# Decoder layer with routed experts on one core: the last stage in plain token order

**Profile.** The page is one execution under the profiler, slowest core; times in us unless marked ns, Lnnn a source line. Parts: engine busy times, 40 slices in busy tenths (PEclk is TensorE's granted clock), DMA queues, the critical chain, the costliest instruction groups (busy, mean ns, idle before and its releaser), DMA issues. The chain is left out here.

```text
span 292.2 us, 10292 instructions
## 1 busy us (share of the span) xinstructions
PE 247.6 (85%) x3184; PEld 196.9 (67%) x3200; DVE 204.1 (70%) x775; ACT 182.3 (62%) x532; POOL 156.6 (54%) x193
## 2 busy tenths in 40 slices
PE   5979999999999999999898987757999999999000
PEld 5756766666766767766576764646998999999000
DVE  5477877777777778898898977766896466664061
ACT  2368787878776666858667586545565666666000
POOL 7688644444453133137584564564687655455261
PEclk9999999999999999999999999999999999999755
DMA  6996300000004453332533332012233222220292
GB/s 156 271 345 187 130 1 0 0 0 0 10 16 112 134 151 87 99 81 91 159 108 100 98 98 82 24 50 69 65 97 107 79 67 64 64 63 28 63 254 63
DMA packets 26140, 26.84 MB, mean 92 GB/s; under 512 B 7585, under 2 KB 19541, under 8 KB 26100
## 3 DMA queue, kind: packets, MB, share of 16 engines
q1 hardware_dynamic: 22166, 20.71, 25.4%
q0 software_dynamic: 2304, 3.98, 3.9%
q10 hardware_dynamic: 1630, 1.65, 2.0%
HBM read 19.27 MB, written 7.78 MB: 93 GB/s over the span
## 5 line engine op out<-in xcount | busy, mean ns | idle before, releaser
L1179 POOL DMA_INDIRECT expert_slots<-rows,slot x32 | 32.1, 1004 | 29.2 <-DVE slot L1024 18.6
L1301 POOL DMA_INDIRECT expert_out<-outrow,dest x35 | 34.8, 994 | 22.8 <-DVE weight L1135 14.4
L764 ACT ACTIVATE probs<-shifted 128x448 f32<-128x448 f32 x64 | 36.9, 577 | 15.7 <-DVE shifted L879 15.1
L562 PE MATMUL ps<-early,probs 128*128 128x128 f32 x256 | 40.5, 281 | 2.5 <-ACT probs L764 2.1
L874 DVE TENSOR_REDUCE top<-ps 128x16 f32<-128x896 f32 x32 | 34.9, 1090 | 8.6 <-PE ps L554 8.4
L879 DVE TENSOR_TENSOR shifted<-ps,top 128x448 f32<-128x448 f32 x64 | 39.4, 618 | 2.0 <-DVE top L874 0.2
L848 ACT ACTIVATE hidt<-ps,w_now 128x128 f32<-128x128 f32 x140 | 40.1, 376 | 0.1
L769 ACT COPY pt<-ps 128x512 f32<-128x512 f32 x64 | 37.4, 585 | 3.9 <-PE ps L562 0.8
L726 PE MATMUL ps<-xgt,w_now 128*128 128x128 f32 x280 | 38.0, 279 | 0.7 <-ACT xgt L842 0.4
L1255 POOL TENSOR_TENSOR rstd<-vareps,neghalf 128x1 f32<-128x1 f32 x32 | 17.8, 556 | 37.9 <-DVE vareps L936 36.8
L744 PE MATMUL ps<-w,hidt 128*128 x280 | 37.5, 277 | 0.0
(11 more groups left out here) (181 smaller groups left out, 521.0 us busy)
## 6 DMA issues: line engine op xcount, KB each, us to landing
kbd<-key_blocks SPq DMA_DIRECT2D x16, 448.0 KB, 3.4
w<-in_w SPq DMA_DIRECT2D x1, 2048.0 KB, 9.3
later_rows<-expert_slots SPq DMA_DIRECT2D x25, 65.0 KB, 1.8
context<-in_ctx SPq DMA_DIRECT2D x32, 28.0 KB
key_blocks<-y SPq DMA_DIRECT2D x2, 448.0 KB, 2.9
key_blocks<-qkt SPq DMA_DIRECT2D x32, 28.0 KB
y<-expert_out SPq DMA_DIRECT2D x4, 224.0 KB
y<-expert_out ACTq DMA_DIRECT2D x4, 224.0 KB
```

The costliest lines, as they stand in the source:

```text
L562: last = nc.tensor.transpose(bank(PT_BANK, m * P, (m + 1) * P), probs[:, h, 2 * m:2 * m + 2, :].rearrange("p h k -> p (h k)"), ident)
L764: nc.scalar.activation(probs[:, h, :, 0:SEQ], shifted[:, h, :, :], ACT.Exp).then_inc(s_exp, 1)
L1179: nc.gpsimd.indirect_dma_start(slots, bass.IndirectOffsetOnAxis(ap=slot[:, ring, 2 * n + rank:2 * n + rank + 1], axis=0), rows[:, ring, n, ...
L1301: nc.gpsimd.indirect_dma_start(ybuf, bass.IndirectOffsetOnAxis(ap=dest[:, n:n + 1], axis=0), outrow[:, n, :], None, bounds_check=2 * YROWS ...
```

**Timings so far.**

- Median of three runs: 295.54 us (295.42 to 296.23)
- The profiled execution's own time: 293.89 us
- Its span: 292.2 us
- TensorE, VectorE, ScalarE, GpSimd busy: 85%, 70%, 62%, 54%
- Moved by DMA: 26.84 MB, mean 92 GB/s
- Packets under 512 B / under 2 KB / all: 7585 / 19541 / 26140

**Task.**

```python
x = x + self_attention(layernorm(x))             # 16 heads, causal
x = x + cross_attention(layernorm(x), ctx)       # 16 heads of 8, window of 64 keys back, rope
flat = layernorm(x).reshape(-1, 128)
logits = flat @ gate_w + gate_b                  # 8 experts
topv, topi = top_k(logits, 2)
topw = softmax(topv)
for e in range(8):                               # only the two chosen experts count for a token
    h = gelu(flat @ w1[e] + b1[e])               # 512 hidden, exact gelu
    acc += (h @ w2[e] + b2[e]) * routing[:, e]
return x + acc.reshape(32, 56, 128)
```

**Patch.** A token's number in plain order is (2 x pair + half) x 56 + place. expert_out, the residual and the result are now indexed by it, and partition p of the last stage holds the tokens 14p to 14p + 13. The four parts of the last stage have 4, 4, 4 and 2 tokens per partition. Each queue loads one rank of all 128 partitions instead of both ranks of half of them, and stores half of the partitions. GpSimd computes the destinations from the old constants during attention step 18. ScalarE writes x2 to DRAM in token order at tile 8 and reads it back into x1, which is free by then, at tile 11.

```diff
-        ybuf = nc.dram_tensor("expert_out", [2 * YROWS, DIM], FP32, kind="Internal").ap()
+        ybuf = nc.dram_tensor("expert_out", [2 * TOKENS, DIM], FP32, kind="Internal").ap()
+        x2buf = nc.dram_tensor("residual", [TOKENS, DIM], FP32, kind="Internal").ap()
 ...
         def quarter(n):
-            return slice(PAIRS // QUARTERS * n, PAIRS // QUARTERS * (n + 1))
+            return slice(4 * n, min(4 * n + 4, RUN))
 ...
             for n in range(QUARTERS):
-                eng.dma_start(y[SPAD * b:SPAD * b + SEQ, :, quarter(n), :], yv[SPAD * b:SPAD * b + SEQ, :, quarter(n), :]).then_inc(f_y[n], 16)
-
-        OWN = PAIRS // QUARTERS - 1
+                eng.dma_start(y[:, rank, quarter(n), :], yv[:, rank, quarter(n), :]).then_inc(f_y[n], 16)
+
+        def own_rows(n, on_pool):
+            at = quarter(n)
+            return slice(at.stop - 1, at.stop) if on_pool else slice(at.start, at.stop - 1)
 ...
-            ops.tensor_tensor(y[:, 0, at, :], y[:, 0, at, :], x2[:, at, :], ALU.add).then_inc(first, 1)
+            ops.tensor_tensor(y[:, 0, at, :], y[:, 0, at, :], x1[:, at, :], ALU.add).then_inc(first, 1)
 ...
-        def store(eng, b):
-
-            ov = out.rearrange("(n b) t d -> b t n d", b=2)
+        def store(eng, half):
+
+            ov = out.rearrange("b t d -> (b t) d").rearrange("(p n) d -> p n d", p=P)
+            lanes = slice(P // 2 * half, P // 2 * (half + 1))
             for n in range(QUARTERS):
                 eng.wait_ge(f_add2, n + 1)
                 eng.wait_ge(f_pool2, n + 1)
-                eng.dma_start(ov[b, :, quarter(n), :], y[SPAD * b:SPAD * b + SEQ, 1, quarter(n), :]).then_inc(f_out, 16)
+                eng.dma_start(ov[lanes, quarter(n), :], y[lanes, 1, quarter(n), :]).then_inc(f_out, 16)
+
+        def move_residual(eng, r):
+
+            if r == 8:
+                eng.wait_ge(s_res, UNITS)
+                xv = x2buf.rearrange("(n b t) d -> b t n d", b=2, t=SEQ)
+                for b in range(2):
+                    eng.dma_start(xv[b], x2[SPAD * b:SPAD * b + SEQ, :, :]).then_inc(f_kept, 16)
+            if r == 11:
+                eng.wait_ge(f_kept, 32)
+                eng.wait_ge(s_res, UNITS)
+                eng.dma_start(x1[:, 0:RUN, :], x2buf.rearrange("(p n) d -> p n d", p=P)).then_inc(f_residual, 16)
 ...
+                move_residual(act, r)
                 if 0 <= r < TILES:
 ...
+                    first = dest_ids[:, 0, 0:1]
+                    nc.gpsimd.tensor_scalar(lane_of[:, 0:1], first, 1.0 / PAIRS, None, ALU.mult).then_inc(f_ids, 1)
 ...
+                    nc.gpsimd.tensor_scalar(token_of[:, :, 1], token_of[:, :, 0], float(TOKENS), None, ALU.add).then_inc(f_ids, 1)
+                    pool.wait_ge(f_ids, 7)
 ...
-                    nc.gpsimd.tensor_copy(rows[:, ring, :, :, DIM + 1], dest_ids[:, bass.ds(q * 2, 2), :]).then_inc(r_ids, 1)
+                    nc.gpsimd.tensor_copy(rows[:, ring, :, :, DIM + 1], token_of[:, bass.ds(q * 2, 2), :]).then_inc(r_ids, 1)
 ...
+            dve.wait_ge(f_residual, 16)
 ...
+            pool.wait_ge(f_residual, 16)
```

More of the change, by code:

```diff
@@ L37 @@
 YROWS = PAIRS * P
+TOKENS = BATCH * SEQ
+RUN = TOKENS // P
 TILES = (2 * BATCH * SEQ + EXPERTS * (P - 1)) // P
@@ L115, in build @@
         x2 = sb("x2", [P, PAIRS, DIM])
+        token_of = sb("token_of", [P, PAIRS, 2])
+        lane_of = sb("lane_of", [P, 3])
         context = sb("context", [P, 2, DIM])
@@ L285, in build @@
         f_y = [sem(f"f_y{n}") for n in range(4)]
-        f_set = sem("f_set")
+        f_set, f_kept, f_residual, f_ids = sem("f_set"), sem("f_kept"), sem("f_residual"), sem("f_ids")
         f_add1, f_add2, f_pool1, f_pool2, f_out = (sem(f"f_{n}") for n in ("add1", "add2", "pool1", "pool2", "out"))
@@ L411, in pad_experts, with load_outputs @@
                 eng.dma_start(slots[bass.ds(at, P), :], padrow[:]).then_inc(padded, 16)
-        def load_outputs(eng, b):
+        def load_outputs(eng, rank):
             all_sent(eng)
@@ L418, in load_outputs, with add_outputs @@
             for n in range(QUARTERS):
-                eng.dma_start(y[SPAD * b:SPAD * b + SEQ, :, quarter(n), :], yv[SPAD * b:SPAD * b + SEQ, :, quarter(n), :]).then_inc(f_y[n], 16)
-        OWN = PAIRS // QUARTERS - 1
-        def add_outputs(ops, eng, n, own, first, second):
-            at = slice(quarter(n).start + own.start, quarter(n).start + own.stop)
-            ops.tensor_tensor(y[:, 0, at, :], y[:, 0, at, :], x2[:, at, :], ALU.add).then_inc(first, 1)
+                eng.dma_start(y[:, rank, quarter(n), :], yv[:, rank, quarter(n), :]).then_inc(f_y[n], 16)
+        def own_rows(n, on_pool):
+            at = quarter(n)
+            return slice(at.stop - 1, at.stop) if on_pool else slice(at.start, at.stop - 1)
+        def add_outputs(ops, eng, n, at, first, second):
+            ops.tensor_tensor(y[:, 0, at, :], y[:, 0, at, :], x1[:, at, :], ALU.add).then_inc(first, 1)
             eng.wait_ge(first, n + 1)
             ops.tensor_tensor(y[:, 1, at, :], y[:, 0, at, :], y[:, 1, at, :], ALU.add).then_inc(second, 1)
-        def store(eng, b):
-            ov = out.rearrange("(n b) t d -> b t n d", b=2)
+        def store(eng, half):
+            ov = out.rearrange("b t d -> (b t) d").rearrange("(p n) d -> p n d", p=P)
+            lanes = slice(P // 2 * half, P // 2 * (half + 1))
             for n in range(QUARTERS):
@@ L1153, in _ @@
             program(dve, step, tile_step, DVE_ORDER)
+            dve.wait_ge(f_residual, 16)
             for n in range(QUARTERS):
                 dve.wait_ge(f_y[n], 16 * 2)
-                add_outputs(nc.vector, dve, n, slice(0, OWN), f_add1, f_add2)
+                add_outputs(nc.vector, dve, n, own_rows(n, False), f_add1, f_add2)
         @block.gpsimd
@@ L1222, in set_up_late @@
                     nc.gpsimd.tensor_copy(tri[:], trif).then_inc(s_tri, 1)
+                    first = dest_ids[:, 0, 0:1]
+                    nc.gpsimd.tensor_scalar(lane_of[:, 0:1], first, 1.0 / PAIRS, None, ALU.mult).then_inc(f_ids, 1)
+                    nc.gpsimd.tensor_tensor(token_of[:, :, 0], dest_ids[:, :, 0], first.broadcast_to([P, PAIRS]), ALU.subtract).then_inc(f_ids, 1)
+                    pool.wait_ge(f_ids, 2)
+                    nc.gpsimd.tensor_scalar(lane_of[:, 1:2], lane_of[:, 0:1], float(SPAD), float(SPAD - SEQ), ALU.is_ge, ALU.mult).then_inc(f_ids, 1)
+                    nc.gpsimd.tensor_scalar(token_of[:, :, 1], token_of[:, :, 0], float(2 * SEQ), None, ALU.mult).then_inc(f_ids, 1)
+                    pool.wait_ge(f_ids, 4)
+                    nc.gpsimd.tensor_tensor(lane_of[:, 2:3], lane_of[:, 0:1], lane_of[:, 1:2], ALU.subtract).then_inc(f_ids, 1)
+                    pool.wait_ge(f_ids, 5)
+                    nc.gpsimd.tensor_tensor(token_of[:, :, 0], token_of[:, :, 1], lane_of[:, 2:3].broadcast_to([P, PAIRS]), ALU.add).then_inc(f_ids, 1)
+                    pool.wait_ge(f_ids, 6)
+                    nc.gpsimd.tensor_scalar(token_of[:, :, 1], token_of[:, :, 0], float(TOKENS), None, ALU.add).then_inc(f_ids, 1)
+                    pool.wait_ge(f_ids, 7)
             def next_keys(u, r):
@@ L1302, in tile_step @@
                         ybuf, bass.IndirectOffsetOnAxis(ap=dest[:, n:n + 1], axis=0), outrow[:, n, :], None,
-                        bounds_check=2 * YROWS - 1, oob_is_err=False).then_inc(sent_sem(r - 1), 16)
+                        bounds_check=2 * TOKENS - 1, oob_is_err=False).then_inc(sent_sem(r - 1), 16)
             program(pool, step, tile_step, POOL_ORDER)
@@ L1308, in _ @@
             all_sent(pool)
+            pool.wait_ge(f_residual, 16)
             for n in range(QUARTERS):
                 pool.wait_ge(f_y[n], 16 * 2)
-                add_outputs(nc.gpsimd, pool, n, slice(OWN, OWN + 1), f_pool1, f_pool2)
+                add_outputs(nc.gpsimd, pool, n, own_rows(n, True), f_pool1, f_pool2)
 def shape_constants():
```

**Forecast.** The end was taken as only transfers and short adds, with ScalarE waiting for PE among the tiles. 295.5 - 1.6 (end) + 0.8 (tiles) = 294.7 us, range 293.0 to 296.7.

**After the run.** The kernel now needs 0.64% more time.

Over 21 executions of each kernel the changed one takes 298.48 us at the median and the kernel before 295.94 us; the ratio is 1.0064, 95% interval 1.004 to 1.0089, so about 1.9 us slower. Executions of either kernel spread over some 5 us, and in the traces of five of the six experiments TensorE's granted clock falls between 192 and 208 us, ahead of the stages compared here; so times are compared by ratios, and traces from the issue of the first later fetch on. The profiled execution after took 298.20 us with a span of 296.5 us; that of before was one of the quickest of its kernel, so the two spans lie 4.3 us apart and not 1.9.

A forecast was written before the change was run, and what follows sets the result against it.

The forecast's parts named there:

- 1.6 us gained at the end: Last loads, adds and stores: 2 KB store runs, a shorter last round and less crowded loads were to save 1.6 us.
- 0.8 us lost among the tiles: Expert tiles near tile 8: the residual's write meeting the later fetches, plus two ScalarE issues, was put at 0.8 us.
- the way to 297.0 us: Tiles 10 and 11: fetch held behind residual's store, ScalarE waiting for it, about 3 us PE stalls; slower had 0.22.
- ScalarE's two issues: Ahead of the gelus: two issues of some 0.4 us each, largely absorbed because ScalarE waits for PE 0.8 us a tile.
- The write's own size: Residual's write near 218 us, about when tile 8 runs: 512 B packets taking 3.8 us of DMA.
- The other half of that way to slower: Tile 11: ScalarE waits for the residual's store to land; with the held fetch, about 3 us of PE stalls.
- longer stores: Last stores: 2 KB runs instead of 512 B, so 0.92 MB needs about 2.9 us of DMA instead of 3.8.
- a shorter last round: Last round: two tokens instead of four, 131 KB instead of 229 KB, an estimated 0.4 us instead of 0.95.
- adds that would end hardly earlier: GpSimd's last adds: its round stays one token, so they end perhaps 0.4 us earlier by less crowded loads.
- the terms named, 0.9, 0.55 and 0.4 us: At the end: store 3.8 to 2.9 us, last round 0.95 to 0.4 us, adds 0.4 us earlier; counted as 1.6 us.
- the 252 GB/s of the load before: Load of expert outputs: a stretch of it alone moved 252 GB/s at DMA share 0.80, 315 at full share.
- GpSimd's seven operations: GpSimd's seven small id operations were to fall in idle time; no cost was added for them.

**Why the prediction was wrong.**

Forecast was 294.7 us, 1.6 us gained at the end against 0.8 us lost among the tiles. Measured was a ratio of 1.0064 (1.004 to 1.0089), about 1.9 us slower.

**The main cause.** The write of the residual to DRAM is issued 0.56 us ahead of the fetches of the first later tiles, and the rows of tile 10 land 5.5 us after their issue. TensorE, which had waited 0.4 us there, waits 4.30 us. With the write and its read back one tile later, behind three of the four fetches, and not an instruction more or less, the kernel took 0.9943 of the time before (0.9897 to 0.9989) instead of 1.0064, and the wait was 0.66 us. With the write alone added to the kernel before, the ratio was 1.0133 (1.0069 to 1.0197). Without write and read back it was 0.9899 (0.9818 to 0.9981). Why a write issued first holds a fetch of another queue stays open.

**The step that failed: 0.8 us for the write among the tiles.** The prediction saw that the write and the fetches meet near 218 us, and that TensorE already waited for one of those fetches; it named a fetch held behind the write as the way to 297.0 us, with about 3 us of stalls, above its own range of 293.0 to 296.7. But its sum put 0.8 us on the meeting, with ScalarE's two issues alone worked out, and left the held fetch out. Over all executions the term measured 3.9 us with the write alone added to the kernel before, and an estimated 4.9 us by the two ratios with and without the residual's move (1.0064 and 0.9899). A fetch that TensorE already waits for has no slack at all: whatever delays it is paid in full. In the profiled execution that was 3.9 us of added wait (4.30 less 0.36) and 2.8 us of slow tiles behind it, 3.86 and 3.04 us where 2.17 and 1.90 stood, because the granted clock was at 0.50 after the idle time; together 6.7 us, where the last load is issued 6.65 us later. With 48 matmuls of ones ahead of tile 10 the clock stayed at 1.00 and tile 11 came after 2.31 us, though the ratio stayed at 1.006; there the fetch had landed 2.6 us before these matmuls ended. The write's own size was low as well: 3.8 us of DMA were counted, and its packets ran from about 218.3 to 223.5 us.

**The other half of that way to slower did not happen.** ScalarE at tile 11 was to wait for the write to land, as part of the way to 297.0 us. TensorE's stall had given the write time: the read back goes out at 230.79 us, right behind the copy ahead of it, and the gelus follow with 0.25 us of idle time.

**The end: the size was too small and the place was wrong.** 1.6 us were counted, from longer stores and a shorter last round, with adds that would end hardly earlier; the terms named, 0.9, 0.55 and 0.4 us, overlap and would make 1.85. Measured were 2.35 us, from the first load's issue to the end of the span 15.6 us against 17.9. All of it is gained before the adds end: 9.3 us from load to last add instead of 11.7, and 6.2 us from there to the end in both. The load runs at 375 to 410 GB/s instead of 252, so once the first rows are there the adds wait only 0.16 us for more. With the load put back to 56 partitions per queue, and the stores left in 2 KB runs, the rate fell to 301 to 307 GB/s and the stretch grew to 17.1 us, in one execution. The prediction took the 252 GB/s of the load before as what a load can do, when that load used 56 partitions per queue; the shape goes with 1.5 us of the gain, and the rest is not divided.

The Trainium skill, page "DMA: Bandwidth & Descriptors", section "Why a DMA increments its semaphore by 16 and not by 1", says that a transfer is spread over the largest number of engines up to 16 that divides the outer dimension of both its sides. By that rule an estimated 14 engines serve 56 partitions and 16 serve 128. The traces agree with the sign, DMA shares of 0.86 and 0.95 in the load by 56 partitions against 1.01 and 1.06 by 128. But 16 to 14 is 1.14, while the rates, 375 to 301 and 410 to 307 GB/s, lie 1.25 and 1.34 apart, so that a part of the gain stays unexplained.

**What was right.** GpSimd's seven operations fell into idle time: its idle time ahead of the next turn shrank from 3.26 to 1.05 us, and the turn began at 108.23 us, before at 108.34. Without the residual's move, and with these operations in it, the kernel gained 2.2 of the 2.35 us of the end, from the first later fetch to the end of the span.

**What to carry to other kernels.**

A bulk transfer placed "where the DMA engines have room" by their mean share (0.1 to 0.5 in these stretches) can still hold the one small fetch that an engine waits for: look up which transfers are issued right behind it, and whether their consumer has any slack. Issue it behind them; one tile later was worth over 1%. Read a transfer's rate as that of its shape, and ask whether all partitions of a tile take part.

**What the hardware showed that was not expected.**

Two hardware queues with work did not take equal turns: from 219 to 221 us ScalarE's queue moved 675 packets and SyncE's 27, though a fetch of 128 rows had been issued on it at 217.98 us; and with the write cut into 140 packets instead of 1,820 TensorE's wait was 4.9 us instead of 4.30. The issues of the later fetches slowed down as well, to 1.75, 2.00 and 1.38 us from each other instead of 1.1. The Trainium skill, page "DMA: Bandwidth & Descriptors", section "Queues, rings and completion order", has each engine go round between the queues that have work, packet by packet. These rows do not show equal turns, and the measurement decides.

How long the fetch was held went with how far behind the write it was issued. In the profiled executions of five kernels with the write at tile 8 the first later fetch went out 0.20, 0.46, 0.56, 0.74 and 0.89 us behind the write, and landed 2.7, 3.8, 5.5, 5.9 and 6.1 us after its own issue. At 0.20 us the queues did share: by 222.75 us, 2.4 us after its issue, all 144 packets of the fetch had moved, beside 624 of the write. At 0.56 us an eighth of the fetch, 18 packets, moved by 219.6 us, and nothing more of SyncE's queue until 220.8. Whether the other seven eighths were late to reach their queue or waited in it, no run here tells.

In the changed kernel's trace a stall of 4.30 us cost 2.8 us more after it ended, with the granted clock at 0.50 from about 223 to 229.75 us.
